# Moving the writes of two distance tables from SyncE's queue to ScalarE's

## The chip, the cores and the metric

One NeuronCore of a Trainium2 chip runs the whole program. The metric is the device time of one execution in microseconds (us), the median of several runs. Engines are named as the profile does: PE is TensorE (PEld its weight loads), DVE is VectorE, ACT is ScalarE, POOL is GpSimd, SP is SyncE. SP computes nothing here; it issues DMAs.

## What is computed

The program is two transformer layers on hidden states of 8 x 512 x 256: a disentangled attention, a feed-forward layer, a second attention and a mixture of experts. The change lies in the first attention, whose reference, cut to its core, is:

```python
q, k, v = split_heads(...)                      # 16 heads of 16
scores = einsum('bhqd,bhkd->bhqk', q, k) / scale
c2p_att = einsum('bhqd,hpd->bhqp', q, pos_k)    # 128 relative positions
c2p = take_along_axis(c2p_att, clip(rel + 64, 0, 127))
p2c_att = einsum('bhkd,hpd->bhkp', k, pos_k)
p2c = swapaxes(take_along_axis(p2c_att, clip(-rel + 64, 0, 127)))
scores = scores + (c2p + p2c) / scale
ctx = softmax(scores) @ v
```

`rel` is a bucketed distance between query and key. What must be added to a score therefore depends on a diagonal of the 512 x 512 matrix.

## The kernel before

The attention stage works in 128 units: 16 heads, two halves of the batch (4 batches each, j = 0 to 3), and four tiles of 128 tokens (t). For each unit the kernel makes two distance tables in SBUF, one value per token, batch and distance (288 or 320 distances): table A from q, table B from k. A table is turned into the form that scores need by a trip through DRAM: it is written as it stands (`c2p_d<-a_stage`, `p2c_d<-b_stage`) and read back with a skew, each partition's row beginning one element earlier than the one before (`c2p<-c2p_d`, `p2c<-p2c_d`, four DMAs of 32 partitions each).

Every engine runs the same loop of steps, written out by hand; there is no scheduler. In step n the following happens, with the unit that it is for:

- PE, for each j: the scores of unit n (L839 to L844, the p2c block is added there by a transposing matmul), table A of unit n+3 (L813), the transposes of the probabilities of unit n-1 (L854), table B of unit n+4 (L825), and once per step the product with v for unit n-2 (L867).
- DVE, for each j: the addition of `c2p` to the scores of unit n (L947), the copy of the transposes (L956), and for even j the copy of table B into `b_stage` (L899). The first addition of a step waits for the c2p read of its unit.
- ACT, for each j: the copy of table A into `a_stage` (L920), one exponential (L905), and for odd j the copy of table B (L899). In every fourth step the context is copied at the end (L931).
- POOL: fills the constant ends of `p2c` (unit n+2) and of `c2p` (unit n+1) at L748, then copies end values of the new tables (L774). Its copy of table B's ends waits for ACT's last copy of the step, and its next p2c fill stands behind it.
- SP: the p2c reads of unit n+2 (L674, four DMAs, which wait for POOL's p2c fill), the c2p reads of unit n+1 (L674, four), three or four loads of q or k for a later head (L211, L213), twice per 8 steps two small table loads, then the write of table A of unit n+3 (L707, waiting for ACT's four copies), the write of table B of unit n+4 (L712, waiting for DVE's and ACT's two copies each), and in every fourth step the context write (L718, waiting for L931).

All these are one queue of instructions on SP: a read of the next step cannot be issued before the writes of this step. `a_stage`, `b_stage`, `c2p` and `probs` have two buffers each; `p2c` and the DRAM tables have four.

Of the kernel before, what the change touches and what calls it, by code (L numbers as in the profile page):

```python
# [64 lines left out]
def build(nc, a, out, taps=None):  # L65
# [8 lines left out]
    with whole:  # L74
# [504 lines left out]
        def width(t):  # L579

            return TABLE - ROWS if t in (0, TPB - 1) else TABLE
# [15 lines left out]
        with ExitStack() as st:  # L597
# [48 lines left out]
            def ahead(i, w, by):  # L646

                return i + (w + by) // BODY, (w + by) % BODY
# [5 lines left out]
            def wait_count(eng, semaphore, count):  # L654

                if not isinstance(count, int) or count > 0:
                    eng.wait_ge(semaphore, count)

            GROUP_LOADS = 16 * (2 * STACK + 1)

            with nc.Block() as block:
                @block.sync
                def _(sp):
                    def written(table_d, w):
                        t = w % TPB
                        return table_d[t, 0:P * HB * width(t)].rearrange("(p b x) -> p b x", p=P, b=HB)

                    def read_skewed(table_d, slot, t, dest, left, done):
                        for g in range(P // ROWS):
                            j0, j1 = varied(t, g)  # L670
                            start = slot * P * HB * TABLE + ROWS * g * HB * width(t) + ROWS - 1 - ROWS * g - first_col(t)
                            skew = bass.AP(table_d.tensor, start + j0,
                                           [[HB * width(t) - 1, ROWS], [width(t), HB], [1, j1 - j0]])
                            sp.dma_start(dest[g * ROWS:(g + 1) * ROWS, :, j0 + left:j1 + left], skew).then_inc(done, 16)  # L674

                    def step(i, w):
                        n = BODY * i + w
                        if is_unit(i, w):
                            wait_count(sp, scores_made, HB * n)
                            apart(sp)  # L680
                        (i2, w2), (i1, w1) = ahead(i, w, 2), ahead(i, w, 1)
                        if is_unit(i2, w2):
                            kt = w2 % TPB
                            sp.wait_ge(b_written[w2 % 2], 16 * (BODY // 2 * i2 + w2 // 2 + 1))
                            apart(sp)
                            sp.wait_ge(p2c_filled, BODY * i2 + w2 + 1)
                            read_skewed(p2c_d, kt, kt, p2c[:, kt], 0, p2c_loaded[kt])
                        if is_unit(i1, w1):
                            t = w1 % TPB
                            sp.wait_ge(a_written[w1 % 2], 16 * (BODY // 2 * i1 + w1 // 2 + 1))  # L690
                            apart(sp)
                            sp.wait_ge(c2p_filled, BODY * i1 + w1 + 1)
                            read_skewed(c2p_d, w1 % 4, t, c2p[:, w1 % 2], (t - 1) * P, c2p_loaded[w1 % 2])
                        if is_unit(i, w) and is_unit(*ahead(i, w, 2 * TPB)):
                            slot = (w // TPB + 2) % 4
                            load_quarter(sp, w % TPB, 2 * i + w // 8 + 1, (w // TPB) % 2, slot, group_loaded[slot])
                        if isinstance(i, int) and i < 0:
                            load_quarter(sp, w % TPB, 0, 1, 1, group_loaded[1])
                        if w % 8 == 0 and is_unit(i, w) and is_unit(*ahead(i, w, 8)):
                            wait_count(sp, a_made, HB * n)  # L700
                            apart(sp)
                            load_head(sp, 2 * i + w // 8 + 1, 1 - w // 8, head_loaded[1 - w // 8])
                        ia, wa = ahead(i, w, A_LEAD)
                        ib, wb = ahead(i, w, B_LEAD)
                        if is_unit(ia, wa):
                            sp.wait_ge(a_copied, HB * (BODY * ia + wa) + HB)
                            sp.dma_start(written(c2p_d, wa), staged(a_stage, wa % 2, wa % TPB)).then_inc(a_written[wa % 2], 16)  # L707
                        if is_unit(ib, wb):
                            wait_count(sp, p2c_loaded[wb % TPB], 64 * (4 * ib + wb // TPB))
                            sp.wait_ge(b_copied_dve, 2 * (BODY * ib + wb) + 2)  # L710
                            sp.wait_ge(b_copied_act, 2 * (BODY * ib + wb) + 2)
                            sp.dma_start(written(p2c_d, wb), staged(b_stage, wb % 2, wb % TPB)).then_inc(b_written[wb % 2], 16)  # L712
                        ic, wc = ahead(i, w, -2)
                        if is_unit(ic, wc) and wc % TPB == TPB - 1:
                            g = wc // TPB
                            sp.wait_ge(ctx_copied, 4 * ic + g + 1)
                            apart(sp)
                            sp.dma_start(ctx_d[ds(2 * ic + g // 2, 1), (g % 2) * HB:(g % 2 + 1) * HB]  # L718
                                         .rearrange("h b m s -> (h b m) s"), ctx_raw[:, g % 2]
                                         ).then_inc(ctx_written[g % 2], 16)  # L720
                        if isinstance(i, int) and BODY * i + w == UNITS - 1:
                            sp.wait_ge(ctx_written[0], 16 * UNITS // TPB // 2)
                            for u in range(2):
                                for c in range(CC):
                                    heads = slice(c * H // CC, (c + 1) * H // CC)
                                    for dest, rows in ((ctx_in, slice(0, D)), (rsum_in, slice(D, 2 * D))):
                                        sp.dma_start(dest[:, u, c], ctx_d[heads, u:u + 1, rows, :]
                                                     .rearrange("h b d s -> h (b d) s")).then_inc(first_ctx_loaded[u], 16)
                    each_step(sp, step)
                    for g in range(2):  # L730
                        sp.wait_ge(ctx_written[g], 16 * UNITS // TPB // 2)
                    sp.wait_ge(first_ctx_loaded[1], 16 * 2 * CC)
# [168 lines left out]
                @block.scalar  # L901
                def _(act):
                    def exp(i, w, j):
                        act.wait_ge(scores_added, HB * (BODY * i + w) + j + 1)
                        act.activation(probs[:, w % 2, j, :], probs[:, w % 2, j, :], ACT.Exp,  # L905
                                       bias=neg_max[:, w % 2, j:j + 1], scale=-1.0).then_inc(exp_done, 1)

                    def step(i, w):
                        ia, wa = ahead(i, w, A_LEAD)
                        ib, wb = ahead(i, w, B_LEAD)  # L910
                        ip, wp = ahead(i, w, -1)
                        iv, wv = ahead(i, w, -2)
                        for j in range(HB):
                            if is_unit(ia, wa):
                                m = BODY * ia + wa
                                act.wait_ge(a_made, HB * m + j + 1)
                                if j == 0:
                                    wait_count(act, a_written[wa % 2], 16 * (BODY // 2 * ia + wa // 2))
                                    wait_count(act, a_ends_copied, m - 1)
                                act.copy(staged(a_stage, wa % 2, wa % TPB)[:, j, :], bank[A_BANK][:, 0:width(wa % TPB)]).then_inc(a_copied, 1)  # L920
                            if j == 0 and is_unit(ip, wp):
                                exp(ip, wp, HB - 1)
                            if j > 0 and is_unit(i, w):
                                exp(i, w, j - 1)
                            if j % 2 and is_unit(ib, wb):
                                copy_b(act, act.copy, ib, wb, j, b_copied_act)
                        if is_unit(iv, wv) and wv % TPB == TPB - 1:
                            g = wv // TPB
                            act.wait_ge(pv_made, BODY * iv + wv + 1)
                            wait_count(act, ctx_written[g % 2], 16 * (2 * iv + g // 2))  # L930
                            act.copy(ctx_raw[:, g % 2], bank[CTX_BANK][:]).then_inc(ctx_copied, 1)  # L931
                    each_step(act, step)
# [1273 lines left out]
```

## Time and profile before

| what | us |
|---|---|
| median of 3 runs | 2654.77 |
| lowest and highest | 2645.20, 2656.44 |
| the profiled execution | 2651.28 |
| its span in the trace | 2649.6 |
| the attention stage in it, about | 165 to 1345 |

The profiled execution is 3.5 us under the median, so a difference worked out in the trace can be laid on the median with an error far smaller than the runs' own spread of 11 us. The stage of the change is some 1180 us of the 2650: what stands before it and behind it (projections, the feed-forward layer, the second attention, the experts) is not touched. To read the stage one takes a window inside it (180 to 1340 us) and asks for busy time and DMA share, then follows single steps in the timeline of each engine, about 9 us each.

### The profile page before, as it was taken

How to read it: one execution, taken by the hardware profiler on the slowest of the kernel's cores; microseconds unless marked ns; L12 is line 12 of the kernel's file. 1: busy time of each engine (PE TensorE's matmuls, PEld its weight loads, DVE VectorE, ACT ScalarE, POOL GpSimd, SP SyncE). 2: the span in 40 equal slices, each digit the busy share in tenths (PEclk: the TensorE clock that was granted, in tenths of full speed). 3: DMA queues.
4: the chain of work that ended last, by engine and by line, in shares of the span. 5: the costliest groups of instructions: out<-in, count | busy, mean ns of one | idle time of the engine just before them, and what ended most of it. 6: DMA issues, size and time to landing. Idle time of an engine off the chain costs nothing. (4 is left out here: it accounts for less than half of the span.)

```text
span 2649.6 us, 47030 instructions
## 1 busy us (share of the span) xinstructions
PE 1948.0 (74%) x13556; PEld 1443.5 (54%) x13557; DVE 1627.4 (61%) x3986; ACT 997.2 (38%) x2034; POOL 896.7 (34%) x1082
## 2 busy tenths in 40 slices
PE   6867777777777777777758999776624438999962
PEld 3436666566666656665645666543413417887631
DVE  8946666666666666666666555258774794444444
ACT  3435555555555555555523233242201103333100
POOL 3112222222222222222222222037763005555576
PEclk9979899888988899889879999886765558999976
DMA  4579999999989899999942110000001044456544
GB/s 147 184 231 291 272 286 280 270 287 271 288 265 288 257 287 285 273 277 290 275 154 84 49 47 32 0 0 0 1 0 35 32 190 139 152 155 144 120 130 124
DMA packets 289511, 456.38 MB, mean 172 GB/s; under 512 B 38464, under 2 KB 224368, under 8 KB 289296
## 3 DMA queue, kind: packets, MB, share of 16 engines
q1 hardware_dynamic: 272688, 410.29, 50.9%
q0 software_dynamic: 16608, 43.44, 6.8%
q8 instruction: 108, 1.77, 0.3%
q14 instruction: 107, 0.88, 0.1%
HBM read 236.65 MB, written 216.92 MB: 171 GB/s over the span
## 5 line engine op out<-in xcount | busy, mean ns | idle before, releaser
L947 DVE CUSTOM_DVE_ANT_0 probs<-bank,c2p 128x512 f32<-128x512 f32 x512 | 351.8, 687 | 422.4 <-PE bank L844 213.1
L905 ACT ACTIVATE probs<-probs,neg_max 128x512 f32<-128x512 f32 x512 | 371.5, 726 | 74.2 <-DVE neg_max L947 74.0
L920 ACT COPY a_stage<-bank 128x320 f32<-128x320 f32 (+1 forms) x512 | 211.4, 413 | 427.7 <-PE bank L813 416.9
L956 DVE COPY probsT<-bank 128x512 f32<-128x512 f32 x512 | 351.3, 686 | 13.2 <-PE bank L854 12.5
L854 PE MATMUL bank<-ident,probs 128*128 128x128 f32 x2048 | 338.2, 292 | 3.9 <-ACT probs L905 3.7
L825 PE MATMUL bank<-tab,k 96*128 96x320 bf16 (+1 forms) x512 | 164.8, 322 | 194.2 <-DVE b_stage L899 143.4
L854 PEld LDWEIGHTS bank<-ident,probs 128*128 128x128 f32 x2048 | 279.3, 153 | 15.9 <-issue 4.5
L774 POOL COPY end_c2p<-a_stage 128x4 f32<-128x4 f32 (+1 forms) x128 | 24.7, 193 | 745.9 <-ACT a_stage L920 591.4
L2144 POOL DMA_INDIRECT p_x_tile<-y_d,p_token x160 | 152.5, 953 | 285.7 <-POOLq L1845 162.5
L844 PE MATMUL bank<-ident,p2c 128*128 128x128 f32 x1280 | 247.6, 295 | 0.0
L839 PE MATMUL bank<-k,q 96*128 96x384 bf16 (+1 forms) x512 | 166.6, 325 | 94.0 <-DMA p2c<-p2c_d 62.5
L825 PEld LDWEIGHTS bank<-tab,k 96*128 96x128 bf16 x512 | 52.5, 103 | 255.6 <-DVE b_stage L899 199.9
L748 POOL COPY c2p<-end_c2p 128x1408 f32<-128x1408 f32 (+2 forms) x192 | 175.4, 933 | 10.7 <-DVE neg_max L947 10.7
L844 PEld LDWEIGHTS bank<-ident,p2c 128*128 128x128 f32 x1280 | 162.2, 155 | 25.4 <-issue 4.1
L2010 PE MATMUL bank<-p_w_all,p_xT 128*128 x640 | 171.1, 390 | 2.0 <-issue 1.8
L1347 POOL TENSOR_TENSOR p_pv<-p_v,p_score 128x1024 f32<-128x1024 f32 (+1 forms) x32 | 144.0, 4535 | 71.7 <-DVE p_attn L1513 48.2
L813 PE MATMUL bank<-tab,q 96*128 96x320 bf16 (+1 forms) x512 | 164.3, 321 | 0.0
L867 PE MATMUL bank<-probsT,v_h 128*32 128x128 f32 x4096 | 163.5, 309 | 0.9 <-DVE probsT L956 0.9
L2153 POOL DMA_INDIRECT p_w_all<-o_sorted_d,p_slot x128 | 123.4, 964 | 53.0 <-issue 35.0
L2087 DVE TENSOR_TENSOR p_h<-bank,p_e_silu 128x128 f32<-128x128 f32 x160 | 46.7, 292 | 151.9 <-ACT p_e_silu L2069 151.9
L841 PE MATMUL bank<-k,q 102*128 102x128 bf16 (+1 forms) x512 | 137.2, 268 | 0.0
L867 PEld LDWEIGHTS bank<-probsT,v_h 128*32 128x32 f32 x4096 | 121.3, 123 | 28.7 <-issue 12.6
(265 smaller groups left out, 3706.1 us busy)
## 6 DMA issues: line engine op xcount, KB each, us to landing
p2c_d<-b_stage SPq DMA_DIRECT2D x64, 640.0 KB, 4.9
c2p_d<-a_stage SPq DMA_DIRECT2D x64, 640.0 KB
p2c_d<-b_stage SPq DMA_DIRECT2D x64, 576.0 KB, 5.2
c2p_d<-a_stage SPq DMA_DIRECT2D x64, 576.0 KB
p2c<-p2c_d SPq DMA_DIRECT2D x256, 144.0 KB, 4.3
c2p<-c2p_d SPq DMA_DIRECT2D x256, 144.0 KB, 4.1
o_sorted_d<-p_o_pair SPq DMA_DIRECT2D x80, 256.0 KB, 2.3
k<-k_stack_d SPq DMA_DIRECT2D x192, 64.0 KB
```

The source lines that it names most:

```text
L748: return pool.tensor_copy(dest[:, :, c0:c1], ends_of[:, side, :].unsqueeze(2).broadcast_to([P, HB, c1 - c0]))
L813: pe.matmul(bank[A_BANK][:, 0:width(t)], q6[NEAR_K, g, j * S + t * P:j * S + (t + 1) * P], tab6[:, w // 8, 0, first_col(t):first_col(t) + ...
L825: pe.matmul(bank[B_BANK][:, 0:width(t)], k6[NEAR_K, g, j * S + t * P:j * S + (t + 1) * P], tab6[:, w // 8, 1, first_col(t):first_col(t) + ...
L839: pe.matmul(sc[:, near], q6[NEAR_K, g, own], k6[NEAR_K, g, j * S + lo * P:j * S + (hi + 1) * P], start=True, stop=False, skip_group_check= ...
L844: last = pe.matmul(sc[:, kt * P:(kt + 1) * P], p2c[:, kt, j, (t - kt + 1) * P:(t - kt + 2) * P], ident[:], start=False, stop=kt == hi, is_ ...
L854: last = pe.transpose(bank[T_BANKS[j % 2]][:, kt * P:(kt + 1) * P], probs[:, w % 2, j, kt * P:(kt + 1) * P], ident[:])
L867: last = pe.matmul(bank[CTX_BANK][MV * j:MV * (j + 1), t * P:(t + 1) * P], v_h[:, w // 8, ((g % 2) * HB + j) * TPB + kt, :], probsT[:, w % ...
L905: act.activation(probs[:, w % 2, j, :], probs[:, w % 2, j, :], ACT.Exp, bias=neg_max[:, w % 2, j:j + 1], scale=-1.0).then_inc(exp_done, 1)
L920: act.copy(staged(a_stage, wa % 2, wa % TPB)[:, j, :], bank[A_BANK][:, 0:width(wa % TPB)]).then_inc(a_copied, 1)
L947: dve.tensor_tensor_reduce(probs[:, w % 2, j, :], bank[S_BANKS[(HB * w + j) % 3]][:], c2p[:, w % 2, j, :], -SCALE, LOWEST, ALU.add, ALU.mi ...
L956: dve.tensor_copy(probsT[:, wp % 2, j], bank[T_BANKS[j % 2]][:].rearrange("p (k q) -> p k q", k=TPB)).then_inc(probsT_copied, 1)
L2010: last = pe.matmul(bank[GU_BANKS[w % 2]][:, 0:2 * INNER], xT[:, w % 2, c, :], weights(of_round[w], 2 * c * INNER, 2 * (c + 1) * INNER), st ...
```

## The change

The two writes leave SP and become the last thing of ACT's step, behind ACT's copies and ahead of the context copy; the waits go with them. Nothing else moves.

```diff
                 def _(sp):
                     def step(i, w):
...
-                        ia, wa = ahead(i, w, A_LEAD)
-                        ib, wb = ahead(i, w, B_LEAD)
-                        if is_unit(ia, wa):
-                            sp.wait_ge(a_copied, HB * (BODY * ia + wa) + HB)
-                            sp.dma_start(written(c2p_d, wa), staged(a_stage, wa % 2, wa % TPB)).then_inc(a_written[wa % 2], 16)
-                        if is_unit(ib, wb):
-                            wait_count(sp, p2c_loaded[wb % TPB], 64 * (4 * ib + wb // TPB))
-                            sp.wait_ge(b_copied_dve, 2 * (BODY * ib + wb) + 2)
-                            sp.wait_ge(b_copied_act, 2 * (BODY * ib + wb) + 2)
-                            sp.dma_start(written(p2c_d, wb), staged(b_stage, wb % 2, wb % TPB)).then_inc(b_written[wb % 2], 16)
...
                             if j % 2 and is_unit(ib, wb):
                                 copy_b(act, act.copy, ib, wb, j, b_copied_act)
+                        if is_unit(ia, wa):
+                            act.wait_ge(a_copied, HB * (BODY * ia + wa) + HB)
+                            act.dma_start(written(c2p_d, wa), staged(a_stage, wa % 2, wa % TPB)).then_inc(a_written[wa % 2], 16)
+                        if is_unit(ib, wb):
+                            wait_count(act, p2c_loaded[wb % TPB], 64 * (4 * ib + wb // TPB))
+                            act.wait_ge(b_copied_dve, 2 * (BODY * ib + wb) + 2)
+                            act.wait_ge(b_copied_act, 2 * (BODY * ib + wb) + 2)
+                            act.dma_start(written(p2c_d, wb), staged(b_stage, wb % 2, wb % TPB)).then_inc(b_written[wb % 2], 16)
```

The helper `written` moves up so that both engines' code can use it. Line numbers behind it shift: the reads L674 are L675 in the changed kernel, ACT's copies L920, L905, L899 and L931 are L911, L896, L890 and L930.

On SP, at the end of a step that writes the context, before the change:

```order
L674 DMA c2p<-c2p_d 32x4x288 x4
L211 DMA k<-k_stack_d 16x2048 x3
L213 DMA k<-far_stack_d 6x2048
L707 DMA c2p_d<-a_stage 128x1152
L712 DMA p2c_d<-b_stage 128x1280
L718 DMA ctx_d<-ctx_raw 128x512
L674 DMA p2c<-p2c_d 32x4x160
```

and with the change, at the same place:

```order
L675 DMA c2p<-c2p_d 32x4x288 x4
L211 DMA k<-k_stack_d 16x2048 x3
L213 DMA k<-far_stack_d 6x2048
L709 DMA ctx_d<-ctx_raw 128x512
L675 DMA p2c<-p2c_d 32x4x160
```

The two table writes are gone between the loads and the next step's first read; in the three steps of four without a context write nothing is left between them.

On ACT, the end of the same step and the start of the next, before:

```order
L920 COPY a_stage<-bank 128x288
L905 ACTIVATE probs<-probs,neg_max 128x512
L899 COPY b_stage<-bank 128x320
L931 COPY ctx_raw<-bank 128x512
L920 COPY a_stage<-bank 128x320
L905 ACTIVATE probs<-probs,neg_max 128x512
```

and with the change:

```order
L911 COPY a_stage<-bank 128x288
L896 ACTIVATE probs<-probs,neg_max 128x512
L890 COPY b_stage<-bank 128x320
L920 DMA c2p_d<-a_stage 128x1152
L925 DMA p2c_d<-b_stage 128x1280
L930 COPY ctx_raw<-bank 128x512
L911 COPY a_stage<-bank 128x320
```

Both writes now stand between the last copy of a step and the first of the next, and ahead of the context copy.

## Rows read from the trace of the kernel before

**Rows 1.** Stage: us; busy of PE, PEld, DVE, ACT, POOL; clock; DMA share; GB/s
```profile
180.00:1340.00 1160.00, 890.34 (x9235) 715.02 (x9234) 732.81 (x1754) 625.99 (x1283) 312.88 (x647) 0.90 0.94 278
```

**Rows 2.** DMA issues from 180 to 1340 us: count, KB each, us to landing
```profile
p2c_d<-b_stage SPq DMA_DIRECT2D x62, 640.0 KB, 4.9
...
p2c<-p2c_d SPq DMA_DIRECT2D x252, 144.0 KB, 4.3
```

**Rows 3.** Waits in the same stretch: who, for what, us in total, times, longest
```profile
DVE probs L947 <- DMA c2p<-c2p_d: 172.9, 73, 8.6
```

**Rows 4.** Timeline of ACT: ends of steps 60 and 61 and what follows
```profile
736.41 0.40 ACT L899 COPY b_stage<-bank 128x288 f32<-128x288 f32 x1
737.10 0.40 ACT L920 COPY a_stage<-bank 128x288 f32<-128x288 f32 x1 [0.28 <-PE bank L813]
...
743.61 0.41 ACT L899 COPY b_stage<-bank 128x320 f32<-128x320 f32 x1
743.91 0.59 ACT L931 COPY ctx_raw<-bank 128x512 f32<-128x512 f32 x1
745.15 0.42 ACT L920 COPY a_stage<-bank 128x320 f32<-128x320 f32 x1 [0.64 <-PE bank L813]
```

**Rows 5.** Timeline of POOL at the same two step ends
```profile
737.18 0.50 POOL L748 COPY p2c<-end_p2c 128x384 f32<-128x384 f32 x1
...
744.33 0.50 POOL L748 COPY p2c<-end_p2c 128x384 f32<-128x384 f32 x1
```

**Rows 6.** Timeline of SP, two steps: start us, us, instruction, count
```profile
737.71 2.41 SPq L674 DMA_DIRECT2D p2c<-p2c_d  x4
740.24 3.30 SPq L674 DMA_DIRECT2D c2p<-c2p_d  x4
...
745.22 0.28 SPq L213 DMA_DIRECT2D k<-far_stack_d  x1
745.63 0.36 SPq L707 DMA_DIRECT2D c2p_d<-a_stage  x1
746.20 0.35 SPq L712 DMA_DIRECT2D p2c_d<-b_stage  x1
746.79 0.65 SPq L718 DMA_DIRECT2D ctx_d<-ctx_raw  x1
747.72 3.01 SPq L674 DMA_DIRECT2D p2c<-p2c_d  x4
```

**Rows 7.** Timeline of DVE: first additions of units 61 and 62
```profile
737.53 0.69 DVE L947 CUSTOM_DVE_ANT_0 probs<-bank,c2p 128x512 f32<-128x512 f32 x1 [0.30 <-PE bank L854]
...
747.15 0.69 DVE L947 CUSTOM_DVE_ANT_0 probs<-bank,c2p 128x512 f32<-128x512 f32 x1 [2.77 <-DMA c2p<-c2p_d]
```

**Rows 8.** Single issues on SP over the run: ns min/median/max
```profile
L707 SPq DMA_DIRECT2D c2p_d<-a_stage x128: 337/350/1248, 165.2 to 1328.9; - x128
```

**Rows 9.** The same of the write of table B
```profile
L712 SPq DMA_DIRECT2D p2c_d<-b_stage x128: 337/350/1703, 162.0 to 1323.0; - x128
```

**Rows 10.** What SP waited for, 180 to 1340 us: us in total, times, longest
```profile
SPq L707 <- ACT a_stage L920: 51.7, 54, 5.1
SPq L674 <- POOL p2c L748: 26.8, 45, 1.7
```

**Rows 11.** Groups of DVE's instructions in that stretch
```profile
L956 DVE COPY probsT<-bank 128x512 f32<-128x512 f32 x499 | 342.4, 686 | 11.2 <-PE bank L854 10.4
L899 DVE COPY b_stage<-bank 128x288 f32<-128x288 f32 (+1 forms) x248 | 115.2, 465 | 5.7 <-PE bank L825 5.6
```

**Rows 12.** Stretches within single steps: columns as in the first group
```profile
694.20:694.80 0.60, 0.60 (x4) 0.53 (x4) 0.50 (x2) 0.00 (x0) 0.00 (x0) 0.50 0.87 277
...
718.40:721.00 2.60, 0.78 (x22) 0.59 (x25) 2.44 (x7) 1.19 (x3) 1.00 (x1) 1.00 0.98 386
722.00:726.00 4.00, 2.15 (x18) 1.65 (x15) 2.88 (x7) 2.38 (x5) 1.26 (x5) 1.00 1.05 241
743.00:744.60 1.60, 0.75 (x6) 0.39 (x6) 1.37 (x4) 1.50 (x4) 0.62 (x3) 1.00 0.60 144
```

More of the change, by code:

```diff
@@ L657, in wait_count, with written @@
                     eng.wait_ge(semaphore, count)
+            def written(table_d, w):
+                t = w % TPB
+                return table_d[t, 0:P * HB * width(t)].rearrange("(p b x) -> p b x", p=P, b=HB)
             GROUP_LOADS = 16 * (2 * STACK + 1)
@@ L663, in _ @@
                 def _(sp):
-                    def written(table_d, w):
-                        t = w % TPB
-                        return table_d[t, 0:P * HB * width(t)].rearrange("(p b x) -> p b x", p=P, b=HB)
                     def read_skewed(table_d, slot, t, dest, left, done):
```

## The prediction, made blind

> **What bounds the kernel now.** I read the stage's busy shares first, then who waits for whom, then two steps in the timeline of every engine.
>
> The shares [rows 1]: over 1160 us of the stage PE is busy 890 us, DVE 733, ACT 626, and the DMA engines have a share of 0.94 at 278 GB/s. No compute engine is full; the DMA engines nearly are. In this window fall some 124 steps of about 9.3 us each (every second step writes a table B of 640 KB, and there are 62 such writes [rows 2]); I count with 122, for the drain of the pipeline.
>
> The waits [rows 3]: the largest wait of the stage for a DMA is DVE's for the c2p read, 172.9 us in 73 waits. It is the one that ties the stage to the DMA queue.
>
> The timeline shows the loop. Step 60 ends with ACT's copy of table B at 736.81 (736.41 + 0.40) [rows 4]. POOL's p2c fill ends at 737.68 [rows 5], SP issues the p2c reads at 737.71, the c2p reads of unit 62 from 740.24 to 743.54 [rows 6], and unit 62's first addition starts at 747.15, released by that read [rows 7]. So from the end of step 60 to the first addition of unit 62, two steps later, pass 10.3 us. From an addition 0 to the end of its step is at least 6.5 us of compute: 737.53 [rows 7] to 744.02 [rows 4]. The loop closes over two steps, (10.3 + 6.5) / 2 = 8.4 us per step, under the mean of 9.3, in which longer steps are mixed. What shortens the path of the c2p read by x thus shortens a step by x/2, as long as the DMA engines can follow: their share leaves 6% of 1160, about 70 us in all, unless their work itself gets cheaper.
>
> **What the change removes: two issues on SP.** In step 61 ACT's last copy ended at 744.02 and POOL's fill at 744.83 [rows 4, 5], so the next p2c reads could have been issued about 0.05 us later, as they were at 737.71 behind 737.68. They were issued at 747.72 [rows 6]. SP was late: it issued loads until 745.50, then table A at 745.63, table B at 746.20, the context at 746.79. The two writes take from 745.63 to 746.79, 1.16 us: two issues of 0.35 [rows 8, 9] and what lies around them. How often is SP late? It waits for table A in 54 of the steps, and its first read waits for POOL's fill in only 45 [rows 10]. In those 45 the write of B costs nothing, because POOL ends last, and the change saves nothing. In the other 77 of 122 it saves up to 1.16 us: a mean of 0.73 us per step.
>
> Of this the steps with a context write must be taken out. There SP waits for ACT's context copy before the next step's reads, and the copy now stands behind the two writes: it ended at 744.50 (743.91 + 0.59) in step 61 [rows 4] and would end about 1.16 later, at 745.7; the context write of 0.65 then lets the reads go at 746.5 instead of 747.72 in this late step, but in a step where SP was in time the reads go up to 1.16 us later. These cancel, so I count nothing for one step in four. That leaves 91 steps x 0.73 = 66 us of SP's time, and half of it, 33 us, in the stage, since the loop spans two steps. Bounds: 0 (the DMA engines are the limit and an earlier read only queues longer), and 66 us (the whole of it, within the 70 us that the DMA engines stand idle).
>
> **What it adds: two issues on ACT.** 256 issues of 0.35 us, median [rows 8, 9], with gaps as on SP: ACT is taken for 1.16 us at the end of every step. ACT's own time is 626 of 1160 us [rows 1], so it has room of 4.3 us a step. What is queued behind the writes is the next copy of table A (and the exponential of the last j of the unit before). After step 60 that copy started 0.29 us behind the last one, at 737.10, after step 61 it started 1.13 us behind, at 745.15 [rows 4]. So it moves by 0.9 us at one end and 0.03 at the other. PE waits for it with the second matmul of table A, and DVE with the second transpose, which it comes to some 2.4 us behind its first addition (an addition, a copy of transposes, a copy of table B and the next addition: 0.69 [rows 7], 0.69, 0.47 [rows 11] and 0.69). The first addition comes 0.7 us after the end of step 60 and 3.1 us after that of step 61 [rows 4, 7]: the slack is at least 3.1 us, and the delayed path takes 1.16 + 0.4 + about 1 for matmul and transposes, 2.6 us. Hidden, then, with 0.5 us to spare; jitter will use that up in some steps. I take 0.1 us a step, 12 us; bounds 0 and, if the cover is gone in all steps, 0.9 x 122 / 2 = 55 us.
>
> **When the writes go.** Table A goes later than a punctual SP would send it, by an exponential and a copy (about 1 us), and earlier than a late SP sent it: 745.63 would be 744.1. Table B the same: 746.20 would be 744.7. The DMA share was 0.60 from 743.0 to 744.6 [rows 12], where SP was busy with small loads; earlier writes would fill such holes. I take zero for the mean of both shifts, as the holes are already counted as the idle 70 us.
>
> **Two streams side by side.** Today writes and reads come one after the other: 386 GB/s while the tables are written, 241 GB/s while they are read [rows 12]. With two queues the p2c reads can run beside the writes. If the 576 KB of p2c reads of a step (four of 144 KB [rows 2]) came at the writes' rate, 2.4 us would become 1.5: up to 0.9 us a step less DMA work, 55 us after halving for the loop. Nothing in the trace shows both kinds side by side for long. At 694.2 to 694.8, where writes end and reads begin, the share fell to 0.87 [rows 12]; a loss of 13% on 3.1 us of writes is 0.4 us a step, 24 us after halving, and that is the other bound. I take 0.2 us a step, halved, 12 us of gain, near the low end, because the path and not the DMA engines' work sets most steps. The Trainium skill (DMA: Bandwidth & Descriptors, Rules for kernel authors) says that spreading DMAs over SP, ACT and GpSimd does not help bandwidth and only saves the issuing sequencer's time; by it this term is zero and the SP term stays.
>
> **Sum.** -33 + 12 - 12 = -33 us. On the profiled 2651 that is 2618, on the median 2655 it is 2622; I put **2620 us**.
>
> **Rivals.** (1) **No change.** The DMA engines at 0.94 are the limit; reads issued earlier wait in the queue. For it: the shares of 0.98 and 1.05 in stretches of a step [rows 12]. Against it: the hole of 0.60 in the same rows. It gives 2645 to 2668. (2) **The writes overtake the reads that are waited for: slower.** At the end of step 61 (744.02) the c2p reads of unit 62 were still in flight and let the addition go at 747.15, 3.1 us later [rows 4, 7]. On one queue the writes wait behind them; on two they may get in front, and two writes of some 600 KB (640 at most [rows 2]) at 386 GB/s are 3.1 us. If the writes got in front by half, c2p lands 1.5 us later in steps of this kind; in half of the steps, and halved once more for the loop, that is 0.38 us a step or 46 us. Beside the forecast's other terms (-33 in all) it gives +13, 2668 on the median; with ACT's bound of 55 in place of 12 it gives +56, 2711. It decides for slower once the mean delay of the c2p landing is over 0.7 us, the mean that SP gives back. Against it: the engines are kept busy meanwhile, so the next reads find the writes done. The Trainium skill (DMA: Bandwidth & Descriptors, Queues, rings and completion order) says that each DMA engine takes its queues in turn, packet by packet, and that SP and ACT have one each; by it the overtaking happens. (3) **More than forecast.** SP's whole time and the side-by-side reads count: -66 - 55 with a small loss, 2545 to 2585. (4) **ACT is held longer in an issue than SP was.** Single issues took up to 1.25 and 1.70 us on SP [rows 8, 9]; two of them are 3 us and go past the cover: +1.8 us in the steps where that happens. At a tenth of the steps it costs 22 us and eats most of the gain; this ends in case (1).
>
> **Chances.** Forecast, 2590 to 2641: 0.45. More, 2545 to 2590: 0.12. No change, with case (4) among it, 2641 to 2668: 0.20. Slower, 2668 to 2711: 0.23. The range for 8 in 10 leaves out the lower half of case (3) and half of the slower case: **2565 to 2680**. A measurement of this kernel can tell about 0.5% from no change, 13 us. Faster by more: 0.57, within: 0.20, slower: 0.23.
>
> **What would show it.** Right: SP reads L675 issued within 0.1 us of POOL's p2c fill in nearly all steps without a context write; DVE's wait for c2p smaller; stage length shorter by some 30 us with a DMA share of 0.95 or more; ACT's wait for PE's table A reduced by what its issues take. Wrong: the first addition 4 us and more behind the step's end (the overtaking), issues on ACT over 0.5 us in the median (case 4), or SP punctual and the c2p landing unchanged (case 1). The chance of my being wrong lies mostly in the halving and in the side-by-side term, neither of which a row shows.

## The result, and the profile after

The changed kernel takes 2702.25 us (median of 10 runs, 2686.01 to 2717.88), the kernel before 2652.44 beside it. The ratio is 1.0195, 95% interval 1.0167 to 1.0223: the change makes the kernel slower by 2.0%, some 50 us, where 33 us of gain were forecast, and the time lies above the range. All ratios below leave out executions in a slower state of the chip (three of ten with the changed kernel and early loads, one of four with 4-byte DMAs), and they compare with the kernel before as it ran in the same batch, so they are not exactly the quotients of the medians shown.

The stage of the change, columns as in [rows 1], over the stretch that holds the same work (1285 instructions of ACT against 1283 before):

```profile
180.00:1390.00 1210.00, 910.16 (x9291) 719.10 (x9292) 737.22 (x1762) 621.51 (x1285) 315.43 (x650) 0.88 0.88 266
```

The same work takes 50 us more, and the DMA engines' share fell from 0.94 to 0.88. Share times length gives their busy time: 1090 us before, 1065 us after, for the same 322 MB. They stand idle for 145 us instead of 70. So the loss is not one of DMA work; something waits longer for something else.

What ended PE's idle time ahead of table B, over the run, in the kernel before (L825). This view of a line adds the waits of its matmuls and of its weight loads (PEld):

```profile
  DVE b_stage L899: 343.3, 351
  DMA q<-q_stack_d: 44.8, 28
```

and in the changed kernel (L816):

```profile
  DVE b_stage L890: 278.2, 321
  DMA q<-q_stack_d: 108.9, 33
```

Where a matmul and its weight load stand still at the same time, these sums count the time twice. Taken apart, us in total, times, longest, before:

```profile
PE bank L825 <- DMA q<-q_stack_d: 32.8, 22, 3.7
PEld bank L825 <- DMA q<-q_stack_d: 11.9, 6, 3.9
```

and with the change:

```profile
PE bank L816 <- DMA q<-q_stack_d: 80.3, 26, 4.9
PEld bank L816 <- DMA q<-q_stack_d: 28.7, 7, 5.2
```

The weight loads' waits fall at the same places as waits of the matmuls. PE stands still for q loads in 26 places of the stage instead of 22, for 3.1 us in the mean instead of 1.5: 47.5 us more in all, near the 50 us of the loss. A wait alone does not show a cause; the experiments below are for that. The largest waits of the stage for other DMAs, in the changed kernel:

```profile
DVE probs L946 <- DMA c2p<-c2p_d: 198.2, 76, 11.0
...
PE bank L830 <- DMA p2c<-p2c_d: 65.2, 43, 8.0
```

DVE's wait for the c2p read, 172.9 us before [rows 3], is 25 us longer. Two profiles of one and the same kernel (table B alone on ACT, below) differ more in this wait, 148.4 and 183.7 us, so the 25 us cannot be told from variation; their waits for q loads were 38.0 and 37.0. SP's waits in the same stretch, to be held against [rows 10]:

```profile
SPq L675 <- POOL p2c L739: 120.6, 67, 3.8
SPq L137 <- PE bank L835: 83.6, 33, 5.8
```

SP is in time more often, but not in nearly all steps, as the prediction had it: its first read of a step waits for POOL in 67 of 126 steps (45 of 125 before). In 33 of these same 67 it had stood before that at the wait for PE's scores, which it was never seen to reach early before. In these 33 steps PE is late, not SP.

One place shows why PE is late. SP in the changed kernel:

```profile
826.79 1.78 SPq L675 DMA_DIRECT2D c2p<-c2p_d  x4
828.70 1.87 SPq L211 DMA_DIRECT2D q<-q_stack_d  x3
831.03 3.36 SPq L675 DMA_DIRECT2D p2c<-p2c_d  x4
```

ACT at the same time:

```profile
829.09 0.33 ACTq L920 DMA_DIRECT2D c2p_d<-a_stage  x1
829.10 0.39 ACT L890 COPY b_stage<-bank 128x288 f32<-128x288 f32 x1
829.60 0.34 ACTq L925 DMA_DIRECT2D p2c_d<-b_stage  x1
830.66 0.40 ACT L911 COPY a_stage<-bank 128x288 f32<-128x288 f32 x1 [1.17 <-PE bank L804]
```

and PE:

```profile
830.47 0.60 PE L845 MATMUL bank<-ident,probs 128*128 128x128 f32 x4
835.96 0.42 PE L816 MATMUL bank<-tab,k 96*128 96x288 bf16 x1 [4.90 <-DMA q<-q_stack_d]
```

The DMA engines meanwhile, columns as in [rows 1]:

```profile
832.00:834.00 2.00, 0.00 (x0) 0.00 (x0) 1.13 (x3) 0.00 (x0) 0.07 (x1) 0.94 1.05 407
834.00:836.00 2.00, 0.04 (x1) 0.04 (x1) 0.00 (x0) 0.00 (x0) 0.00 (x0) 0.50 1.00 276
```

This is a step with w % 4 == 3 (w is the step's number in the loop body). The last three q loads for the next head and batch half were issued from 828.70 to 830.57, and in the next step PE waits for them ahead of its first table B of that half. Both table writes went out at 829.09 and 829.60 on ACT's queue. From 832 to 834 the engines moved 407 GB/s, the rate at which tables are written (386 in [rows 12]), and the q loads were complete only at 835.96, 5.4 us behind their last issue. PE stood 4.90 us, and its granted clock, 0.94 from 832 to 834, was 0.50 from 834 to 836, which is 1.2 GHz.

The order was the same in most places. Of 29 such steps with the change, the write of table A was issued ahead of the end of the last load's issue in 24, by 1.2 us in the median, and table B's in 20; in the kernel before both stood behind it in all 30. Being ahead delays the loads in two ways. At the place above they were in flight together with the writes. At others SP itself sent them late and slowly:

```profile
562.96 3.05 SPq L211 DMA_DIRECT2D q<-q_stack_d  x3
568.54 0.42 PE L816 MATMUL bank<-tab,k 96*128 96x288 bf16 x1 [4.20 <-DMA q<-q_stack_d]
```

Both writes had gone out at 561.12 and 561.65 there, the three issues took 3.05 us, where the kernel before takes 1.35 in the mean, and the loads were in place 2.5 us behind the last of them.

The matmul that waits does not read q. In the code all 13 loads of a half, seven of k and six of q, count into one semaphore, and the first table B, which reads k alone, waits for the full count:

```python
if j == 0 and t == 0:
    wait_count(pe, group_loaded[g], GROUP_LOADS * (i + (1 if g else 0)))
...
pe.matmul(bank[B_BANK][:, 0:width(t)], k6[NEAR_K, g, j * S + t * P:j * S + (t + 1) * P],
...
```

The first matmul that reads these q rows is table A's, one step later. So this wait comes from how the semaphores are laid out as much as from the queues. A semaphore of its own for k would take it away from table B; no run tried that.

The kernel before at the like place, SP's queue:

```profile
724.05 1.29 SPq L211 DMA_DIRECT2D q<-q_stack_d  x3
725.49 0.35 SPq L707 DMA_DIRECT2D c2p_d<-a_stage  x1
726.04 0.35 SPq L712 DMA_DIRECT2D p2c_d<-b_stage  x1
```

and PE, which goes from the transposes to table B without a wait for the loads; a wait for a p2c read lay just ahead:

```profile
727.02 0.39 PE L839 MATMUL bank<-k,q 96*128 96x256 bf16 x1 [2.67 <-DMA p2c<-p2c_d]
728.09 1.06 PE L854 MATMUL bank<-ident,probs 128*128 128x128 f32 x4
729.17 0.42 PE L825 MATMUL bank<-tab,k 96*128 96x288 bf16 x1
```

There the loads had been issued ahead of both writes on the same queue, and they were in place 3.8 us behind their last issue at the latest. Where PE did wait for them in the kernel before, they came 3.5 us behind it in the median, with the change 4.4.

### The profile page after: what moved, and what is told of

Same layout as the page of the kernel before. It is cut to its first block and busy times, and to the rows that moved or that the text cites. A ratio compares the mean times of both kernels' runs of the same rounds, so it can differ in the third digit from the quotient of the medians.

```text
span 2699.2 us, 47114 instructions
## 1 busy us (share of the span) xinstructions
PE 1962.1 (73%) x13556; PEld 1441.5 (53%) x13557; DVE 1631.5 (60%) x3986; ACT 991.4 (37%) x2034; POOL 896.7 (33%) x1082
## 5 line engine op out<-in xcount | busy, mean ns | idle before, releaser
L911 ACT COPY a_stage<-bank 128x320 f32<-128x320 f32 (+1 forms) x512 | 210.8, 412 | 495.0 <-PE bank L804 464.4
L896 ACT ACTIVATE probs<-probs,neg_max 128x512 f32<-128x512 f32 x512 | 371.2, 725 | 50.6 <-DVE neg_max L946 50.5
L816 PE MATMUL bank<-tab,k 96*128 96x320 bf16 (+1 forms) x512 | 166.3, 325 | 209.9 <-DVE b_stage L890 111.8
L816 PEld LDWEIGHTS bank<-tab,k 96*128 96x128 bf16 x512 | 52.5, 102 | 269.0 <-DVE b_stage L890 166.4
L890 DVE COPY b_stage<-bank 128x288 f32<-128x288 f32 (+1 forms) x256 | 119.2, 466 | 55.2 <-PE bank L816 55.1
L2152 POOL DMA_INDIRECT p_w_all<-o_sorted_d,p_slot x128 | 124.2, 970 | 53.3 <-issue 35.4
```

The source lines that it names most:

```text
L816: pe.matmul(bank[B_BANK][:, 0:width(t)], k6[NEAR_K, g, j * S + t * P:j * S + (t + 1) * P], tab6[:, w // 8, 1, first_col(t):first_col(t) + ...
L2152: pool.indirect_dma_start(gathered(t % TPB, k), None, o_sorted_d, bass.IndirectOffsetOnAxis(slot[:, t, k:k + 1], 0)).then_inc(g_loaded[t % ...
```

## The experiments

Eleven kernels ran, one of them twice, in three batches with the kernel before in each (medians 2647.80, 2646.67 and 2644.91 us). The three theories: (1) the writes on ScalarE's queue pass the q and k loads that PE waits for in every fourth step; (2) they pass the c2p reads that DVE waits for, the prediction's own rival; (3) ScalarE's time for the issues. A table of all runs stands at the end of this section. Waits for q loads in the expectations and in the text below are the line's sums, matmuls and weight loads together (44.8 before, 108.9 with the change); the table has PE's own beside them.

**Loads one step earlier, on the changed kernel.** SP's load of a quarter is moved one step ahead:

```diff
-                        if is_unit(i, w) and is_unit(*ahead(i, w, 2 * TPB)):
-                            slot = (w // TPB + 2) % 4
-                            load_quarter(sp, w % TPB, 2 * i + w // 8 + 1, (w // TPB) % 2, slot, group_loaded[slot])
+                        il, wl = ahead(i, w, 1)
+                        if is_unit(il, wl) and is_unit(*ahead(il, wl, 2 * TPB)):
+                            slot = (wl // TPB + 2) % 4
+                            load_quarter(sp, wl % TPB, 2 * il + wl // 8 + 1, (wl // TPB) % 2, slot, group_loaded[slot])
```

> The changed kernel with one more edit: each quarter of the q and k loads of a later head is issued one step earlier on SP. Theory 1 (the writes on ScalarE's queue pass the q and k loads that SP issued just before them, and PE needs the last of these loads in every fourth step): PE's wait for the q loads at L816 (109 us over the run) falls under 20 us, the stage gets shorter by 40 to 80 us, the time is 2625 to 2665. Theory 2 (the writes pass the c2p reads that DVE waits for): the loads are not what is late, the time stays at 2690 to 2710. Theory 3 (ScalarE's time for two issues a step): also 2690 to 2710.

Measured: ratio to before 1.0016 (0.9979 to 1.0054); the median of all ten executions is 2662.91 us, 0.6% above the 2647.80 of its batch. The wait for the loads:

```profile
  DMA q<-q_stack_d: 5.9, 2
```

Most of the loss is gone with a change that touches neither ACT nor the writes, though DVE's wait for c2p stays long:

```profile
DVE probs L947 <- DMA c2p<-c2p_d: 199.1, 71, 10.9
```

**The same edit on the kernel before**, as the control.

> The kernel before with the same edit of the loads and nothing else, as the control. Its wait for the q loads is 45 us. Theory 1: 10 to 40 us faster than before (2612 to 2642), so less than the edit gives in the changed kernel. Theories 2 and 3: the same gain or none, and the difference between the two kernels with early loads stays at 50 us.

Measured: 2649.75 us, 1.0014 (0.9990 to 1.0039), the wait down to 5.0 us. The edit gives nothing here, less than theory 1's figure: the same line's wait for DVE's copies of table B rose from 343.3 to 445.4 us (matmuls and weight loads together), so the waiting changed its name. DVE's wait for c2p is 171.7 us, as before. What counts is the difference between the two kernels. It was 2.0% without early loads; with them it is 0.02% by the ratios, known to some 0.4%, and 13 us or 0.5% by the medians of all ten executions. So at least three quarters of the loss of the change lie in these loads, and a rest of up to 0.5% is not excluded. The control also shows that a wait on the page must not be taken for time at its face value.

**The writes of three steps in four on ACT**, those of the steps with w % 4 == 3 on SP:

```diff
+                        if w % 4 == 3 and is_unit(ia, wa):
+                            sp.wait_ge(a_copied, HB * (BODY * ia + wa) + HB)
+                            sp.dma_start(written(c2p_d, wa), staged(a_stage, wa % 2, wa % TPB)).then_inc(a_written[wa % 2], 16)
...
-                        if is_unit(ia, wa):
+                        if not (w % 4 == 3) and is_unit(ia, wa):
```

and the same for table B.

> The changed kernel, but in every fourth step (w % 4 == 3), the one whose q and k loads complete a new head half that PE begins in the next step, both writes stay on SP behind these loads. Theory 1 (the writes pass exactly these loads): PE's wait for q loads back at 35 to 55 us over the run, the 50 us of loss gone, 2640 to 2660. Theory 2 (the writes pass the c2p reads in any step): three quarters of the loss stay, 2680 to 2695. Theory 3 (ScalarE's time): the same, 2680 to 2695.

Measured: 2647.85 us, 0.9987 (0.9962 to 1.0011). As theory 1 had it. Theory 3, and theory 2 for three steps in four, are out as the main cause; that the writes pass c2p reads in the fourth step alone would fit this run too, and it is the early loads that speak against it.

**The complement: one step in four on ACT.**

> The complement: the writes are on ScalarE's queue in the steps with w % 4 == 3 alone, on SP in the other three. Theory 1: PE's wait for q loads at 90 us or more and all or more of the loss, 2690 to 2720. Theories 2 and 3: a quarter of it, 2655 to 2670.

Measured: 2687.89 us, 1.0175 (1.0134 to 1.0216), just under the range expected. The wait in the two kernels, first with three steps in four on ACT, then with one in four:

```profile
  DMA q<-q_stack_d: 39.2, 30
```

```profile
  DMA q<-q_stack_d: 81.5, 36
```

A quarter of the moved writes, those right behind the last loads, makes some nine tenths of the loss (seven tenths at the low end of the interval), and the other three quarters make none that shows. The profiled execution of the second was the shortest of its four, its span 2663.7 us, so its wait, under the 90 expected, may be on the low side.

**Table A alone on ACT, table B alone on ACT.** In each the other write stays where it was on SP.

> Only the write of table A on ScalarE. It is ready about half a microsecond before the step's end and SP would issue it behind the loads, so of the two writes it is the one that passes them for longest. Theory 1: most of the loss, 2670 to 2700, and PE's wait for q loads over 70 us, where the write of table B alone had 45 or so and no loss. Theories 2 and 3: like table B alone, 2630 to 2650.

> Only the write of table B on ScalarE, table A's stays on SP behind the loads. Theory 1: half of the bytes can pass the loads, so a quarter to two thirds of the 50 us loss, 2665 to 2685. Theory 2: the same share. Theory 3: one issue in place of two, again about half. If the loss is whole or none, the two writes are not alike.

Measured: table A alone 2665.74 us, 1.0059 (1.0028 to 1.0090), its wait 60.4 us; table B alone 2634.57 us, 0.9968 (0.9933 to 1.0003), its wait 47.4. Neither came as expected: A alone costs a third of the loss and not most of it, B alone costs nothing. The sizes are alike, the order against the loads is not. With A alone on ACT it was issued ahead of the end of the last load's issue in 19 of 30 such steps, 0.7 us ahead in the median; B alone in 12 of 30 (16 when the kernel ran again), within 0.1 us of it in the median. That fits the order of the two costs, which no further run tested. The two together cost more than the sum of both.

**Table B alone, again**, with more rounds.

> The same kernel as with table B alone on ScalarE (0.9968, interval 0.9933 to 1.0003), with more rounds, to tell its gain from none: a ratio of 0.994 to 0.999 if it is real, 1.000 within 0.002 if not.

Measured: 2644.34 us, 1.0001 (0.9974 to 1.0028). The first gain did not come again.

**What the issues cost ScalarE.** The kernel before, with two small DMAs per step on ACT and the writes left on SP. The first form of it wrote 128 rows of 4 bytes:

```diff
+                        if is_unit(ia, wa):
+                            act.wait_ge(a_copied, HB * (BODY * ia + wa) + HB)
+                            wait_count(act, small_written[0], 16 * (BODY * ia + wa))
+                            act.dma_start(small_d[0], ident[:, 0:1]).then_inc(small_written[0], 16)
```

> The kernel before, its table writes left on SP, with two additional DMAs of 128 x 4 bytes issued by ScalarE at the end of each step behind the same waits, so that ScalarE pays for the issues and no bytes move to its queue. Theories 1 and 2: within 10 us of before. Theory 3: most of the 50 us, 2685 to 2710.

Measured: 3331.36 us, 1.2538 (1.2422 to 1.2654). This is no measure of an issue: the DMA engines were busy throughout at 181 GB/s instead of 278.

```profile
q1 hardware_dynamic: 131233, 208.15, 99.2%
q10 hardware_dynamic: 23616, 0.09, 3.1%
```

The small writes' own queue (q10) took 3.1% of the engines for its 0.09 MB, and the large transfers' queue (q1) took 99.2% for 208 MB, where before it took 93.0% for 319 MB in the same 1160 us. ACT also waited for its small DMA's landing, which stands in the way of a clean reading. The second form writes 16 rows of 512 bytes to 32 places in turn and waits for the DMA of two steps before:

```diff
+                            wait_count(act, small_written[wa % 2], 16 * (BODY // 2 * ia + wa // 2))
+                            act.dma_start(small_d[wa], ident[0:16, :]).then_inc(small_written[wa % 2], 16)
```

> The kernel before with two additional DMAs per step on ScalarE, of 16 x 512 bytes each, to a place of their own each, behind the waits of the writes; the wait for the earlier small DMA is two steps old. In place of the run with 4-byte rows, which slowed every transfer. Theory 3: 2680 to 2710. Theories 1 and 2: within 10 us of before.

Measured: 2661.15 us, 1.0062 (1.0041 to 1.0084), 16 us, more than the 10 that theories 1 and 2 allowed and far from the 50 of theory 3. ACT's issues are about a third of the loss at most; the 16 us include what the small transfers themselves do.

**The same two small DMAs on SP**, one behind each table write.

> The kernel before with the two small additional DMAs of 16 x 512 bytes per step issued by SP, one behind each table write, in place of ScalarE. It doubles the time on SP that the prediction counted as the change's gain. If SP's issue time sets the c2p reads as the prediction had it (1.16 us a step in 77 of 122 steps, more steps late now, half of it in the stage): 33 to 66 us slower, 2680 to 2715. If the DMA engines' work sets the stage and SP's lateness only moves the waiting from the queue to SP: 0 to 15 us slower.

Measured: 2685.76 us, 1.0166 (1.0131 to 1.0201), 44 us. The same bytes cost 28 us more from SP than from ACT. SP's waits show that nothing is left of its slack: its first read waits for POOL in 3 steps, against 45.

```profile
SPq L709 <- ACT a_stage L928: 26.3, 36, 3.3
SPq L676 <- POOL p2c L756: 2.0, 3, 0.8
```

So time added on SP does reach the stage. The two issues took 0.43 and 0.46 us in the median, 108 us over 122 steps; 44 us are 0.4 of that, and the 28 us by which SP's form costs more than ACT's are a quarter.

**Table B on ACT except behind the last loads.**

> Table A's write on SP, table B's on ScalarE except in the steps with w % 4 == 3, where it stays on SP behind the loads. Theory 1: PE's wait for q loads at 35 to 45 us, and at least as fast as table B alone on ScalarE in all steps (ratio 0.997): 0.990 to 0.998, 2620 to 2642. If table B does not pass the loads anyway, since SP sends them in time: the same ratio as with all steps.

Measured: 2634.82 us, 0.9960 (0.9935 to 0.9984), the wait 36.5 us. Against B in all steps (1.0001 and 0.9968 in two runs) its interval overlaps both, so the exception is not shown to matter here. A gain of 0.4% over before stands in one batch only, as that of table B alone had before it did not come again.

**Table B on ACT and the loads one step earlier.**

> Table B's write on ScalarE and the q and k loads one step earlier. Theory 1: the wait for q loads is gone, 5 to 20 us faster than with table B alone, 2615 to 2635, the fastest of all. If the early loads only push the reads behind them, as the control (1.0014) suggests: 2635 to 2650.

Measured: 2623.96 us, 0.9926 (0.9899 to 0.9952). This beats both kernels, by 0.7% the one before, in six executions of one batch, not repeated. DVE's wait for c2p is short:

```profile
DVE probs L949 <- DMA c2p<-c2p_d: 149.2, 67, 8.7
```

The first profile of table B alone had the same, 148.4 us, and its second 183.7, so this wait does not explain the gain. The early loads alone gave nothing and B alone gave nothing that held; why the two together do was not taken apart further.

| kernel | median us | ratio to before, interval | wait for q loads, us: line's sum | PE's matmuls alone |
|---|---|---|---|---|
| before | 2652.44 | 1 | 44.8 | 32.8 |
| changed | 2702.25 | 1.0195 (1.0167 to 1.0223) | 108.9 | 80.3 |
| changed, early loads | 2662.91 | 1.0016 (0.9979 to 1.0054) | 5.9 | 2.7 |
| before, early loads | 2649.75 | 1.0014 (0.9990 to 1.0039) | 5.0 | 2.2 |
| three steps in four on ACT | 2647.85 | 0.9987 (0.9962 to 1.0011) | 39.2 | 28.9 |
| one step in four on ACT | 2687.89 | 1.0175 (1.0134 to 1.0216) | 81.5 | 62.3 |
| table A alone on ACT | 2665.74 | 1.0059 (1.0028 to 1.0090) | 60.4 | 45.4 |
| table B alone on ACT | 2634.57 | 0.9968 (0.9933 to 1.0003) | 47.4 | 38.0 |
| the same, again | 2644.34 | 1.0001 (0.9974 to 1.0028) | 47.6 | 37.0 |
| table B on ACT, three steps in four | 2634.82 | 0.9960 (0.9935 to 0.9984) | 36.5 | 26.6 |
| table B on ACT, early loads | 2623.96 | 0.9926 (0.9899 to 0.9952) | 4.5 | 2.0 |
| small 512-byte DMAs on ACT | 2661.15 | 1.0062 (1.0041 to 1.0084) | 50.0 | 35.4 |
| small 512-byte DMAs on SP | 2685.76 | 1.0166 (1.0131 to 1.0201) | 40.7 | 32.4 |
| small 4-byte DMAs on ACT | 3331.36 | 1.2538 (1.2422 to 1.2654) | 67.2 | 44.1 |

## Why the prediction was wrong

**The step that failed** is the one headed "When the writes go". It looked at where the writes stand in time, found them a little later or earlier, saw the small loads that keep SP busy just there, and took "zero for the mean of both shifts". The shift in time was indeed small. What changed was the order against the loads: on SP's queue the q and k loads stood ahead of the writes, on two queues they mostly do not (24 of 29 steps for table A). In every fourth step PE waits for the last of these loads within one step, and this term, taken as zero, is most of the loss: PE's own wait for them grew from 32.8 to 80.3 us; with early loads it is 2.7 us, and 1.0195 becomes 1.0016; with the writes of every fourth step alone on ACT the ratio is 1.0175.

**Rival (2) had the mechanism and the wrong victim.** It saw the writes get in front of reads that are waited for, gave it 2668 to 2711, and the result of 2702 lies in that. But it named the c2p reads, so it is luck that its range holds the result. Their wait was 25 us longer, within what two profiles of one kernel differ by, and it is as long (199.1) in the kernel with early loads, which loses 0.5% at most against its control: whatever grew there costs little. Why a later c2p read costs less than a later q load was not tested. The Trainium skill (DMA: Bandwidth & Descriptors, Queues, rings and completion order) says that a DMA engine takes the queues that it has work for in turn, packet by packet; the loads that took 5.4 us from their last issue while the engines ran at the writes' rate agree with it. I put 0.23 on that side; the row of PE's wait for q loads (32.8 us in 22 waits in the stage, at most one in every fourth step) would have led to it, had I asked of every read in flight who needs it next, and not of the largest wait alone.

**The 33 us from SP's time: not there.** This is the second step that failed. SP was to be in time in nearly all steps without a context write; it was in 67 of 126, against 45 of 125. The two writes had taken 99 us of SP's issuing in the stage. Summed from SP's timeline, with the short pauses inside a group of issues, its other issues took 813 us before and 869 with the change, the q and k loads alone 182 and 233. So more than half of the time came back as slower issues of what stayed on SP. Kernels that give SP time back and leave the loads mostly in peace gain nothing clear either: 0.9987 with three steps in four moved, 1.0002 by the ratios between the two kernels with early loads, 1.0001 and 0.9968 with table B alone. Only table B with early loads gained, 0.7%. That time added on SP costs 44 us does not carry over to time taken away.

**ACT's cost: about right.** 12 us were taken, and 16 measured with two small DMAs of its own, their transfers included. The "next copy 0.9 us later" did not occur at the place above: behind the step's end at 829.49 ACT's next copy started at 830.66 and had waited for PE, not for an issue. Issues on ACT took 0.33 us in the median, table A's 0.39 and table B's 1.95 at most, so case (4) was at most rare.

**Table A "an exponential and a copy later": wrong.** ACT issued it at 829.09, when its last copy had just begun or was about to (829.10), since the DMA's semaphore wait names the copies of table A alone. In 124 of 125 steps of the stage it went out ahead of that copy's end, 0.45 us in the median. That put it further ahead of the loads, and it fits that table A alone costs 0.6% and table B alone nothing.

**Side by side: the size fits, the effect does not.** The DMA engines' busy time fell by 25 us, 0.2 us a step, as taken (shares are given to 0.01, so this is 25 with an error of about 8); no row shows that writes and reads side by side are what did it. It bought nothing, as the engines only stood idle longer. The Trainium skill (DMA: Bandwidth & Descriptors, Rules for kernel authors) says that spreading DMAs over the issuing engines does not help bandwidth; this trace agrees to within these 2%.

**The halving for the two-step loop** was not tested by itself. The 44 us from SP are 0.4 of the issue time added, which is nearer a half than the whole.

## What to carry to other kernels

Moving DMAs to a second queue does not only take issue time off the first: it removes an order that nobody wrote down. Before such a move, list every transfer that stands ahead of the moved ones in the old queue, ask who waits for it within the next few microseconds, and either leave the move out at these places or issue these transfers a step earlier. Look also at what a wait really counts: here the matmul that stood still needed none of the late bytes. A stage whose DMA share falls while it gets longer does not lack bandwidth, but that alone does not name the cause: with the two small DMAs on SP the share fell too, to 0.89, and there it was SP's time.

## What the hardware showed that I had not expected

ACT's DMA of table A was issued ahead of the start of the copy that stands before it in program order in 93 of 125 steps (829.09 against 829.10 in the rows above) and ahead of its end in 124. So a DMA behind compute instructions on ACT did not wait for them where no semaphore said so. And with 128 rows of 4 bytes twice per step, 0.09 MB in the window, the large transfers on the other queue went slower: 208 MB in 1160 us where 319 MB went before, 25% more time for the kernel, while 16 rows of 512 bytes cost 0.6%. The two forms differ in the size and number of the rows, in writing to one place or to 32, and in how recent the DMA is that ACT waits for; which of these made the difference was not separated. The Trainium skill (DMA: Bandwidth & Descriptors, Specifications) gives 512 bytes as the least transfer for line rate and a read-modify-write below it; these runs agree in direction.
